# Starting V by pieces of its weight, loading q's weight later, and moving the last token's q and the first outputs in among the last chunks

### What does this kernel compute?

```python
# layer 0: linear attention with a squared-outer-product feature map, then a routed FFN
q = (x @ Wq.T).reshape(B, T, 16, 16); k = (x @ Wk.T)...; v = (x @ Wv.T).reshape(B, T, 16, 64)
qf, kf = feature_map(q), feature_map(k)        # normalise 16 values, x (outer) x, / 4
# per chunk: o = tril(qf kf^T) v + qf @ state ;  state += kf^T v
o = o / (sum over the past of qf . kf + 1e-10)
x = layernorm(x + o @ Wo.T)
last = x[:, -1]                                # the last token selects one of 8 experts
sel = argmax(softmax(gelu(last @ Wp1 + bp1) @ Wp2 + bp2))
x = layernorm(x + 0.3 * ((gelu(x @ W1[sel] + b1) @ W2[sel] + b2) @ Wo2 + bo))
```

### Which lines change?

At the start, chunk 1's x is loaded between the second and the third piece of V's weight. TensorE does the matmuls of each piece for three of the four V halves of chunks 0 and 1 as it lands, with chunk 0's k after the second piece and chunk 1's k after the third; the fourth V half follows. q's weight is loaded once two V halves are done, and centred at chunks 8 to 11 of the pass and not 3 to 6. The last token's q is projected after chunk 20 and its features are made there, between those of the chunks. Query features of output chunk 0 are made at chunks 28 and 29, in a buffer of their own (`qf[0]`, in XR). At the end of the pass `kq(0)`, `qfT(0, .)` and the first scores stand between the last state products; the scaled total state, `kq(1)`, `query_small(2)` and `router_out` come later, within the first chunk of the output loop. `soth` moves out of QFT, and the merge is written in place.

```diff
@@ order of the transposes' banks
-T_ORDER = [("kq", 0), ("qfT", 0), ("qfT", 1), ("kq", 1), ("rt", 0)]
+T_ORDER = [("kq", 0), ("qfT", 0), ("qfT", 1), ("rt", 0)]
+T_ORDER += [("kq", 1), ("oT", 0), ("qfT", 2), ("qfT", 3), ("kq", 2), ("rt", 1)]
...
+LAST = 20
+def q_n(ci):
+    return ci if ci <= LAST else ci + 1
@@ buffers
+        qf = [XR[:, 0:2048].bitcast(BF16)[:, 0:2176]] + [kf[i % 2] for i in range(1, NO)]
-        soth = QFT[:, 0:2600].bitcast(F32)
+        soth = X1T[:, 0:2600].bitcast(F32)
@@ gpsimd (loads; own_rows of the last two chunks go after even_odd(1))
             for j in range(4):
                 eng.dma_start(WP[:, 4096 + 2048 * j:4096 + 2048 * (j + 1)], ...)
-            for ci in range(1, 2 * NO):
+                if j == 1:
+                    load_x(1)
+            for ci in range(2, 2 * NO):
@@ sync
+            eng.wait_ge(s["v_ps"], 2)
             for j in range(4):
                 eng.dma_start(wstage[1][:, 512 * j:512 * (j + 1)], d["wq"]...)
             eng.wait_ge(s["v_ps"], 4 * NO)
             eng.dma_start(WP1, d["wp1"]).then_inc(s["wp"], 16)
+            eng.wait_ge(s["t_ps"], T_AT["qfT", 1] + 1)
@@ tensor
+            def begin():
+                for j in range(4):
+                    eng.wait_ge(s["wv%d" % j], 16)
+                    for n in range(3):
+                        if j == 0 and n % 2 == 0:
+                            eng.wait_ge(xsem[n // 2], 16)
+                        for k in (2 * j, 2 * j + 1):
+                            ins = eng.matmul(vb[n], xt[n // 2][:, 128 * k:128 * (k + 1)],
+                                             wv3[:, k, 512 * (n % 2):512 * (n % 2 + 1)], start=(k == 0), stop=(k == 7))
+                        if j == 3:
+                            ins.then_inc(s["v_ps"], 1)
+                    if j == 1:
+                        eng.wait_ge(s["wkc"], 4)
+                        qk(0)
+                    if j == 2:
+                        qk(1)
+                eng.wait_ge(s["v"], 1)
+                ... # second V half of chunk 1, 8 matmuls
-            for ci in range(2 * NO):
+            begin()
+            for ci in range(2, 2 * NO):
                 project(ci)
-                if ci >= 2:
-                    state(ci - 2)
-            ... # last token's q, then state(30), state(31)
+                if ci == LAST:
+                    ... # last token's q
+                state(ci - 2)
@@ tensor, the turn to the outputs
-            eng.wait_ge(s["v"], 4 * NO)
-            eng.wait_ge(s["cr"], 2 * NO + 1)
-            kq(0)
-            scores(0, 0); scores(0, 1); qfT(0, 0); qfT(0, 1); scores(0, 2); scores(0, 3)
-            kq(1)
-            router(0)
+            eng.wait_ge(s["v"], 4 * NO - 2)
+            kq(0)
+            state(2 * NO - 2)
+            eng.wait_ge(s["v"], 4 * NO - 1)
+            qfT(0, 0)
+            eng.wait_ge(s["cr"], 2 * NO)
+            scores(0, 0)
+            eng.wait_ge(s["v"], 4 * NO)
+            scores(0, 1)
+            qfT(0, 1)
+            state(2 * NO - 1)
+            scores(0, 2); scores(0, 3)
+            router(0)
+            eng.wait_ge(s["cr"], 2 * NO + 1)
@@ tensor, output loop: kq(1) after output(0, .), router_out after oT(0), kq(2) after qfT(1, 1)
@@ vector
-                if 3 <= ci < 7:
+                if 8 <= ci < 12:
                     ... # centre one piece of q's weight
+                if ci == LAST:
+                    var(LAST + 1, 1, 0, 256, sql)
+                    key_features(LAST)
+                    scale(LAST + 1, 1, 0, 256)
+                    ... # shift, wrap, features of the last token
+                if ci == 2 * NO - 4:
+                    query_small(0)
+                if ci == 2 * NO - 3:
+                    query_features(0)
             key_features(2 * NO - 1)
-            eng.wait_ge(s["st_ps"], 2 * NO - 1)
-            query_small(0)
-            query_features(0)
-            ... # the last token's var, scale, features
             ... # the merge, sfree
             query_small(1)
             query_features(1)
-            query_small(2)
-            ... # STOT: the total state scaled and masked, stot
@@ vector, output loop, i == 0, after both divides
+                    total()          # STOT, stot
+                    query_small(2)
```

More of the change, by code:

```diff
@@ L34 @@
 C_E8, C_ONE, C_N = 349, 357, 485
-T_ORDER = [("kq", 0), ("qfT", 0), ("qfT", 1), ("kq", 1), ("rt", 0)]
-for _i in range(NO):
+T_ORDER = [("kq", 0), ("qfT", 0), ("qfT", 1), ("rt", 0)]
+T_ORDER += [("kq", 1), ("oT", 0), ("qfT", 2), ("qfT", 3), ("kq", 2), ("rt", 1)]
+for _i in range(1, NO):
     T_ORDER += [("kq", _i + 2)] if _i + 2 < NO else []
@@ L43 @@
     T_ORDER += [("qfT", 2 * _i + 3)] if _i + 1 < NO else []
-    T_ORDER += [("rt", {0: 1, 1: 3, 2: 5}[_i])] if _i in (0, 1, 2) else []
+    T_ORDER += [("rt", {1: 3, 2: 5}[_i])] if _i in (1, 2) else []
     T_ORDER += [("x1T", _i - 12)] if _i >= 12 else []
@@ L155, in build_nc @@
         xnl = OSB[0:1, 128:512]
-        stf = X1T[:, 0:2600].bitcast(F32)
+        sql = X1T[0:1, 2600:3112].bitcast(F32)
         STOT = X1T[:, 2600:3900]
@@ L219, in _ @@
                     own_rows(ci - NO - NX - 1)
-            for j in range(NO - NX - 1, NO):
-                own_rows(j)
             def even_odd(i):
@@ L228, in even_odd @@
                     eng.wait_ge(s["t_ps"], T_AT["kq", i - 2] + 1)
-                if i == 0:
-                    eng.wait_ge(s["kf"], 2 * NO)
+                else:
+                    eng.wait_ge(s["kf"], NO + i + 1)
                 for a in range(2):
@@ L250, in load_w2 @@
                                        bass.IndirectOffsetOnAxis(ap=idx[:, 8 + f:9 + f], axis=0)).then_inc(s["w2"], 16)
+            for j in range(NO - NX - 1, NO - 2):
+                own_rows(j)
             eng.wait_ge(s["eoz"], 1)
@@ L254, in _ @@
             even_odd(1)
+            own_rows(NO - 2)
+            own_rows(NO - 1)
             masks(0, 0)
@@ L328, in _, with qk @@
         def _(eng):
+            def qk(ci):
+                x = xt[ci % NX]
+                n = q_n(ci)
+                if n >= 2:
+                    eng.wait_ge(s["cr"], n - 1)
+                c0 = 256 if ci < NO else 0
+                for k in range(8):
+                    ins = eng.matmul(qkb[n % 2][:, c0:512], x[:, 128 * k:128 * (k + 1)], wqk3[:, k, c0:512],
+                                     start=(k == 0), stop=(k == 7))
+                ins.then_inc(s["qk_ps"], 1)
+            def begin():
[15 more added lines that the diff above has]
+                eng.wait_ge(s["v"], 1)
+                for k in range(8):
+                    ins = eng.matmul(vb[0], xt[1][:, 128 * k:128 * (k + 1)], wv3[:, k, 512:1024], start=(k == 0), stop=(k == 7))
+                ins.then_inc(s["v_ps"], 1)
             def project(ci):
@@ L331, in project @@
                 eng.wait_ge(xsem[ci % NX], 16 * (ci // NX + 1))
-                if ci == 0:
-                    eng.wait_ge(s["wkc"], 4)
                 if ci == NO:
                     eng.wait_ge(s["wqc"], 4)
-                if ci >= 2:
[L337 to L342, removed]
+                qk(ci)
                 for w in range(2):
                     n = 2 * ci + w
-                    if n >= 3:
-                        eng.wait_ge(s["v"], n - 2)
+                    eng.wait_ge(s["v"], n - 2)
                     for k in range(8):
-                        if n == 0 and k % 2 == 0:
-                            eng.wait_ge(s["wv%d" % (k // 2)], 16)
                         ins = eng.matmul(vb[n % 3], x[:, 128 * k:128 * (k + 1)], wv3[:, k, 512 * w:512 * (w + 1)],
@@ L371, in state @@
                 ins.then_inc(s["st_ps"], 1)
-            for ci in range(2 * NO):
+            begin()
+            for ci in range(2, 2 * NO):
                 project(ci)
-                if ci >= 2:
-                    state(ci - 2)
[L378 to L384, removed]
+                if ci == LAST:
+                    eng.wait_ge(s["cr"], LAST)
+                    eng.wait_ge(s["xlb"], 1)
+                    for k in range(8):
+                        ins = eng.matmul(qkb[(LAST + 1) % 2][0:1, 0:256], rtb[:, k:k + 1], wqk3[:, k, 0:256],
+                                         start=(k == 0), stop=(k == 7))
+                    ins.then_inc(s["qk_ps"], 1)
+                state(ci - 2)
             def tuse(name, i):
@@ L400, in kq @@
                     eng.transpose(t[:, 256 + 128 * b:384 + 128 * b], xe[i % 2][:, 128 * b:128 * (b + 1)], ident[:])
-                eng.transpose(t[:, 768:896], kf[i % 2][:, 2048:2176], ident[:]).then_inc(s["t_ps"], 1)
+                eng.transpose(t[:, 768:896], qf[i][:, 2048:2176], ident[:]).then_inc(s["t_ps"], 1)
             def qfT(i, half):
@@ L407, in qfT @@
                     c = HEAD[8 * half + p]
-                    ins = eng.transpose(t[:, 128 * p:128 * (p + 1)], kf[i % 2][:, 128 * c:128 * (c + 1)], ident[:])
```

(98 more changed lines are left out.)

2 lines of the change are left out of this document (removed).

### What did one profiled run look like?

One profiled execution on the slowest core, in us unless ns is written; L12 is line 12 of the kernel. 1 busy time (PEld: TensorE's weight loads), 2 busy tenths in 40 slices (PEclk: granted clock), 3 DMA queues, 4 the chain that ended last, 5 costly groups with the idle time before them and its releaser, 6 DMA issues.

```text
span 703.8 us, 12795 instructions; the slowest of 8 cores (684.5 to 703.9 us)
## 1 busy us (share of the span) xinstructions
PE 617.3 (88%) x4343; PEld 320.7 (46%) x4411; DVE 342.4 (49%) x772; ACT 320.5 (46%) x490; POOL 150.3 (21%) x203
## 2 busy tenths in 40 slices
PE   1599999999977986788788799998999899989992
PEld 0255555555535654445445345443544354434441
DVE  4188766888888656577666510043004400360026
ACT  0133334655544674567668374224513452353123
POOL 4000100222122332554554300022001300130011
PEclk9999999999995998999999899999999999999997
DMA  8943592232021011786766900001001100020002
GB/s 140 182 80 51 74 151 48 47 45 32 1 90 32 2 31 31 149 155 119 118 122 123 159 22 1 0 31 60 2 0 61 61 0 1 31 90 1 1 30 119
DMA packets 16254, 43.85 MB, mean 62 GB/s; under 512 B 2736, under 2 KB 2752, under 8 KB 15808
## 3 DMA queue, kind: packets, MB, share of 16 engines
q0 software_dynamic: 9136, 23.09, 22.1%
q1 hardware_dynamic: 7056, 19.96, 8.4%
HBM read 57.71 MB, written 8.39 MB: 94 GB/s over the span
## 4 chain that ended last, share of the span: by engine, by line
PE 65%; ACT 9%; DVE 7%; issue 6%; DVEq 5%; DMA 3%; another core or an unknown queue 3%; SPq 1%; ACTq 0%
PE p L609 16%; PE p L350 15%; PE p L595 12%; PE p L340 6%; PE p L466 3%; DMA cf<-bp 3%; ACT qfT L693 3%; DVEq L1119 3%; PE p L365 2%; PE p L621 2%; ACT att L700 2%; DVE st L1120 1%; PE p L418 1%; PE p L448 1%
## 5 line engine op out<-in xcount | busy, mean ns | idle before, releaser
L350 PE MATMUL p<-wproj 128*128 128x512 bf16 x494 | 117.2, 385 | 10.3 <-DMA wproj<-wv 9.3
L595 PE MATMUL p<-x1T,wproj 128*128 128x512 bf16 x500 | 111.2, 379 | 7.0 <-ACT wo_h L789 6.3
L609 PE MATMUL p<-wo_h,pre 128*128 128x512 bf16 x501 | 110.1, 379 | 1.5 <-issue 1.1
L292 POOL TENSOR_TENSOR feat<-vx,wproj 128x1024 f32<-128x1024 bf16 x16 | 34.2, 2146 | 268.5 <-DVE st L1125 268.5
L1100 DVE RECIPROCAL st<-st 128x1 f32<-128x1 f32 x16 | 2.6, 164 | 166.7 <-ACT st L807 166.7
L350 PEld LDWEIGHTS p<-wproj 128*128 128x128 bf16 x512 | 50.2, 99 | 69.6 <-issue 14.2
L595 PEld LDWEIGHTS p<-x1T,wproj 128*128 128x128 bf16 x512 | 49.8, 98 | 67.7 <-issue 8.2
L609 PEld LDWEIGHTS p<-wo_h,pre 128*128 128x128 bf16 x512 | 50.1, 98 | 60.4 <-issue 0.9
L639 ACT CAST vx<-p 128x512 bf16<-128x512 f32 x64 | 37.4, 587 | 81.0 <-PE p L350 81.0
L239 POOL TENSOR_SCALAR_AFFINE_SELECT att<-att 128x512 bf16<-128x512 bf16 x64 | 44.6, 719 | 94.1 <-ACT att L700 94.0
L789 ACT ACTIVATE wo_h<-p,cf 128x512 bf16<-128x512 f32 x64 | 42.6, 687 | 45.1 <-PE p L595 45.1
(11 more groups left out here) (174 smaller groups left out, 811.7 us busy)
## 6 DMA issues: line engine op xcount, KB each, us to landing
xr<-xres SPq DMA_DIRECT2D x16, 512.0 KB
out<-qfT SPq DMA_DIRECT2D x16, 512.0 KB, 2.8
wproj<-xo POOLq DMA_DIRECT2D x16, 256.0 KB, 5.1
wproj<-xw POOLq DMA_DIRECT2D x16, 256.0 KB, 3.8
wproj<-wv POOLq DMA_DIRECT2D x4, 512.0 KB, 16.7
wo_h<-wo POOLq DMA_DIRECT2D x1, 2048.0 KB, 20.1
xn<-wo POOLq DMA_DIRECT2D x2, 1024.0 KB, 16.5
pre<-wk SPq DMA_DIRECT2D x4, 256.0 KB, 4.6
```

The costliest lines, as they stand in the source:

```text
L350: ins = eng.matmul(vb[n % 3], x[:, 128 * k:128 * (k + 1)], wv3[:, k, 512 * w:512 * (w + 1)], start=(k == 0), stop=(k == 7))
L595: ins = eng.matmul(g, W1E[:, 2048 * k + 128 * ft:2048 * k + 128 * (ft + 1)], x1t3[:, k, :], start=(k == 0), stop=(k == 7))
L609: ins = eng.matmul(g, W2E[:, 1024 * f + 128 * dt:1024 * f + 128 * (dt + 1)], HSB[:, 512 * f:512 * (f + 1)], start=(f == 0), stop=(f == 15))
```

### What were the times without the change?

| what | value |
|---|---|
| median of 3 runs | 711.96 us (703.93 to 718.5) |
| the profiled execution's own time | 705.64 us |
| its span, slowest core | 703.9 us |
| spans of all cores | 684.5 to 703.9 us |
| PE busy | 617.3 us, 88% |
| VectorE, ScalarE, GpSimd busy | 342.4, 320.5, 150.3 us |
| PE idle ahead of line 340, all of it | 13.1 us, 12.0 of it for the centred k weight (L854) |
| PE idle ahead of line 350, all of it | 10.3 us, 9.3 of it for V's weight |
| share of the chain that ended last on PE | 65% |

### What was predicted before the run?

TensorE was taken to set the pace, idle only at the start and the turn to the outputs. Start 4.5, turn 6.5 and clock 2.5 made 13.5 us off 712: 698 us predicted, range 688 to 707.

### What happened to the run time?

New time over old: 0.994, so faster.

The changed kernel took 703.54 us (median of 20 runs, 699.44 to 727.97) against 707.96 us (703.21 to 723.33, 20 runs) before. The ratio is 0.994, 95% interval 0.9911 to 0.9969: 0.6% faster, about 4.4 us, a third of the 13.5 us forecast. The profiled execution took 701.57 us.

A forecast was written before the change was run, and what follows sets the result against it.

The forecast's parts named there:

- the start: Before the pass over the chunks: about 4.5 us won, from fewer V matmuls after the last weight piece and an earlier landing.
- the 6.5 us forecast for the turn: From the pass to the outputs: first output matmul 8 us sooner, 6.5 kept after work moved behind it.
- the 2.5 for the clock: TensorE's granted clock, 0.50 from 210 us: busier TensorE before the outputs may hold it up; 2.5 us counted.
- the matmuls done ahead: At the start: only 14 V matmuls, about 6 us at worst, follow V's last weight piece; 3 to 4 us fall away.
- an earlier landing: At the start: q's weight no longer shares the DMA engines, but chunk 1 goes ahead of two pieces; 1 us counted.
- The path from the last key features to the first output: At the turn: only the last state product (about 1.3 us) and merge (1.8 us) follow; first output at 210.7, 8 us sooner.
- later features only as the way to a slower kernel: In the pass: about 6 us of vector work on busy VectorE could make TensorE wait and lose its clock; then about 716 us.
- The work put behind the first output: After the first output matmul: chunk 1's keys and the scaled total state stand there, cutting the turn's 8 us to 6.5.
- the 6 us that a full clock was thought to be worth: In the first output work, at clock 0.50: another 6 us go if a busier TensorE holds the clock up.
- the gain of the start would come whole to the end of the pass: In the pass over 32 chunks: TensorE is busy without a gap, so the start's gain arrives whole at its end.

### Why was the prediction wrong in its size?

The direction was right and the size was not: 13.5 us were forecast, and 4.4 us measured (ratio 0.994, interval 0.9911 to 0.9969). **The main cause is that each end of the pass has a second wait or a second place that took most of the gain back: the start wins 1.6 us and not 4.5, and the turn, which does bring the first output matmul forward, pays 2.3 us in the pass and 2.9 us in the first output chunk.** In the mean of the cores, 1.6 - 2.3 + 6.6 - 2.9 gives 3.0 us, and output chunk 2 begins 2.9 us sooner (242.4 to 239.5). Of the 6.5 us forecast for the turn and the 2.5 for the clock, 1.2 us came in all: by so much output chunk 2 began sooner in a kernel with only the turn changed. In the mean of all cores' spans the whole change measured 3.7 us; the 0.8 us beyond output chunk 2 no run explains (the traces show 1.3 less from output chunk 3 to the FFN, in one execution each). Nor do the whole times of the two halves add: in the same mean the new start alone gave 3.5 us and the new turn alone 3.3. The account here is by stages up to output chunk 2.

- **The start was sized at 4.5 us: 3 to 4 for the matmuls done ahead, and 1 for an earlier landing. It measured 1.6 us** (chunk 2's k at 32.1 and not 33.7 us), and 2.4 us in a kernel with the new start alone; other traces of either start put it between 1.6 and 2.8. The matmuls did fall away: 3.3 us from the last piece of V's weight to chunk 2, where it was 9.1. The landing went the other way. The last piece was issued 0.6 us later, behind chunk 1's x, and its issue to landing was 22.7 us and not 20.0; with chunk 1's x put back behind the weight it was 20.2 again (one run). q's weight, whose removal I credited, had no part in that. And a wait that I never looked at was right behind: VectorE has the small constants only at 29.5 us, before and after (29.6), and chunk 2 began no less than 2.37 us later on any core, so at about 31.9. On six of eight cores of the changed kernel it began just then. By these rows that wall alone caps the gain at 1.8 us; the one run that was to move the constants forward put k's weight behind them and didn't test it. The step that failed was taking the wait named first for the only one. The Trainium skill, page "DMA: Bandwidth & Descriptors", section "Queues, rings and completion order", says that each DMA engine goes round-robin between the queue rows that have work. That the constants shared the engines with weights on another queue fits it; that loads of 0.5 to 8 KB, the last issued at 10.45 us, took 8.8 to 19.1 us to land (core 7) doesn't follow from it, and no run isolates it.
- **The path from the last key features to the first output was said to shrink by 8 us. It shrank by 7.5** (11.5 to 4.0 us on the slowest cores): right. What was missed is that the features themselves come later. The last token's q costs TensorE 1.03 us within the pass and, by taking one of two alternating banks, a wait of 1.21 us at chunk 21: the pass grew from 162.84 to 165.17 us. In a kernel with only the turn changed it was 165.18 as well, with only the start changed 162.84. Past that, the features end 12.4 to 12.5 us after chunk 31's q and k begin and not 11.4, with chunk 0's query features now made ahead of them on VectorE (a reading of its order, not tested); so the turn won 6.6 us and not 7.5. I had later features only as the way to a slower kernel, by VectorE's load; that load came to about 1 us, and the larger part came by the bank.
- **The work put behind the first output was priced at 1.5 us (8 to 6.5). It took 2.9:** output chunk 0 grew from 10.1 to 13.0 us, with and without the new start. Chunk 1's seven transposes, their copy (0.91 us) and a wait for it (1.25 us) now stand inside, at half clock. The term was mis-sized by half; that it is these pieces is read from the trace, no run put one of them back.
- **The clock was to give 2.5 us, a part of the 6 us that a full clock was thought to be worth. It gave nothing:** 0.50 from 210 to past 230 us, as before, and TensorE still did only 2.34 and 2.81 of 5 us around 210. With its idle stretches filled by matmuls that nobody reads, the clock stayed at 1.00 on six of eight cores, and the first two output chunks took 22.9 us and not 26.0, 21.5 where the clock held throughout. So a full clock gave 3.1 to 4.5 us here, with the time of the unread matmuls still in it, and not 6: TensorE still waited for ScalarE's copies, 1.02 us each. The Trainium skill, page "TensorE: Matmul & The Clock Gate", says in "Part 1" that "the default state is throttled, and activity releases the throttle"; the filled kernels agree, by the windows at 1.00 where there was 0.50.
- **That the gain of the start would come whole to the end of the pass held:** with only the start changed the pass was 162.8 us long, as before, and the first output 2.4 us sooner.

### What carries over to other kernels?

When a wait is to be shortened, look for the one that ends next after it, and bound the gain by that: at a start with saturated DMA queues a few small constants can be the wall behind the weights, and the order of issue decides which of them is late. Work moved off the turn between two stages is not gone; count its time where it lands and the buffer that it takes there, and don't count on a higher clock from less idle time: here it came only once the gaps were filled.

### What did the runs show of the hardware?

- Seven loads of 0.5 to 8 KB put ahead of k's weight on one queue pushed it into the time when the DMA engines were full (share 0.81 to 1.07 from 5 to 30 us): VectorE began its third piece at 27.35 us and not 8.49 (core 3), and chunk 2 began at 40.6 and not 32.1 us.
- Matmuls without any use made the kernel's stages shorter: 104 of them, 122 columns each, took 6.4 us of TensorE (2.08, 1.55, 1.34, 0.81 and 0.59, core 3), and the two chunks around them took 3.1 us less.
- In every profile the output loop was slower on one die, from output chunk 3 to the FFN 146.1 us against 131.7 before and 131.8 against 143.4 after (means of the dies), with nearly equal clocks (0.958 and 0.956, 0.966 and 0.965). That is several times the effect of this change. Which die it is goes with the chip: on one chip die 1 was the slower in all 17 executions compared, of five kernels, by 6 to 18 us in the medians of the spans, on another die 0 in all 13, of three kernels, by 9 to 18 us. Its cause is open. So two kernels are better compared in the mean of all cores' spans, which here told 3 us apart where the slowest core did not.
